# A chunked recurrent scan on one core: blocks of 12 steps instead of 8, and each step in three groups instead of two

## The chip, the cores and the metric

One core of a Trainium2 chip runs the whole program in one launch. The metric is the device time in microseconds (us). Before the change it is 4572.06 us, the median of 3 runs (4571.18 to 4579.87).

## What is computed

The program is two layers. The first begins with a recurrent scan, followed by a projection, a layer norm and a mixture of 8 experts; the second is an attention and a mixture of 16 experts. Only the scan and the projection behind it matter here. Cut to that, the reference is:

```python
x_sub = x[:, ::2]                                   # 4096 tokens -> 2048 steps, 256 channels
x_sub = x_sub * rsqrt(mean(square(x_sub), -1) + EPS) * g_norm
x_proj, gate = split(einsum('bld,ed->ble', x_sub, w_in) + b_in, 2, axis=-1)
c_sum = Cm.sum(axis=0)                              # 64 states
def step(h, xt):                                    # h: 256 channels x 64 states
    h = tanh(h * A + xt[:, :, None] * Bm)
    y = h @ c_sum + Dv * xt
    return (h, y)
h_last, ys = scan(step, h0, x_proj)
out = einsum('bld,ed->ble', ys * silu(gate), w_out) + b_out
out = repeat(out, 2, axis=1)                        # added to x, then normed
```

## The kernel before

All data are f32. The 256 channels lie as two halves (`DH` = 2) of 128 partitions.

`scan_chunks` does not run 2,048 steps one after the other. It cuts the sequence into 8 chunks (`CHUNKS`) of 256 steps (`LEN`) that run side by side, so that one step handles 8 x 64 = 512 columns (`GW`) for each half of the channels. Every chunk begins 32 steps early (`WARM`) from a state of zero; at the end the states after the lead-in are compared with the true ones (L304 to L310), and only if any differs does the program run the sequential `scan_steps`. So there are 288 steps, in blocks of `BL` = 8: 4 blocks of lead-in and 32 blocks whose outputs count.

Four engines work on a step. GpSimd (`products`, L322) makes `xb` = x * B up to four steps ahead (`RING_X`). VectorE (`steps`) makes `ha` = h * A (L267) and `u` = ha + xb (L271), both in PSUM, first for half 0 and then for half 1; each `u` waits for its own `ha`. ScalarE (L341) writes tanh(u) into `hist`, the history of states, which has two halves of one block each. When a block is complete, TensorE (`outputs`, L357) makes y = h @ c_sum: for each of the 64 states s it multiplies a diagonal 128x128 matrix `diag[:, s]` that holds c_sum[s] with `hist[..., s]`, the states s of all 8 steps, 2 halves and 8 chunks, 128 columns, 64 elements apart in the partition, and sums the 64 products in one PSUM bank. VectorE then adds y to Dv * x in place in `xpT` (`take_y`, L278).

The order is set by semaphores and by each engine's program order. On VectorE a block is: `slab` (the x columns of the next block, L256), the 8 steps, then `take_y` of the block before, which waits for `y_done`. ScalarE may write into a half of `hist` only when the products of the block that was in it are done; TensorE needs the whole block's tanh (`h_ready`) and its PSUM bank read (`y_taken`).

Ahead of the scan, `load_scan_weights` issues on SP's queue the loads of A, B, Cm and Dv, then one load of all of x (4 MB) into `k.stream` (L197), then the store of x_proj (L200), which the sequential path would need. Behind the scan, after a barrier of all engines, `project_out` loads w_out, b_out and wg on SP's queue (L514 to L516); TensorE waits for all three, then makes the projection (L588, L589); VectorE adds it to `k.stream` (L530) after a wait for x and goes on with the layer norm.

Of the kernel before, what the change touches and what calls it, by code (L numbers as in the profile page):

```python
# [5 lines left out]
P = 128  # L6
# [13 lines left out]
NS = 64  # L20
# [6 lines left out]
BL = 8  # L27
# [156 lines left out]
def load_scan_weights(nc, k, a):  # L184

    with ExitStack() as loc:
# [31 lines left out]
def scan_chunks(nc, k, a):  # L218
# [6 lines left out]
    NMAIN = LEN // BL  # L225
    NWARM = WARM // BL
    with ExitStack() as ctx:
        sb, sem = k.sbuf(ctx), k.stage_sem
        hist = sb("h_hist", [P, 2, BL, DH, GW])
        diag = sb("csum_diag", [P, NS, P])  # L230
# [9 lines left out]
        ha, u = ps[:, 3:5, :], ps[:, 5:7, :]  # L240
        block = ctx.enter_context(nc.Block())

        def ring(B):
            return (B - NWARM) % 2

        @block.vector
        def _(dve):
            dve.memset(hist[:, ring(-1), BL - 1, :, :], 0.0).then_inc(h_zero, 1)
# [3 lines left out]

            def slab(B, slot):

                src = k.xpT[:, :, bass.ds(B * BL, TP)].rearrange("p h (c l) -> p h c l", l=LEN)[:, :, :, 0:BL]
                dve.tensor_scalar(xs[:, slot, :, :, :], src, 1.0, None, ALU.mult).then_inc(xs_ready, 1)  # L256

            def steps(B, slot):
                for t in range(BL):
                    prev = hist[:, slot, t - 1] if t else hist[:, 1 - slot, BL - 1]  # L260
                    for g in range(DH):
                        n = 2 * BL * B + 2 * t + g
                        if isinstance(n, int) and n < 2:
# [9 lines left out]
            def take_y(m, bank):  # L273

                dve.wait_ge(y_done, m + 1)
                for h in range(DH):
                    cols = k.xpT[:, h, bass.ds(WARM + m * BL, TP)].rearrange("p (c l) -> p c l", l=LEN)[:, :, 0:BL]
                    last = dve.scalar_tensor_tensor(cols, cols, k.Dv[:, h:h + 1],  # L278
                                                    ps[:, 1 + bank, 0:BL * DH * CHUNKS].rearrange("p (t h c) -> p h c t", t=BL, h=DH)[:, h],
                                                    ALU.mult, ALU.add)  # L280
                last.then_inc(y_taken, 1)

            slab(0, ring(0))
            for B in range(NWARM):
                slab(B + 1, ring(B + 1))
                steps(B, ring(B))
            dve.wait_ge(k.x_saved, 16)
            slab(NWARM + 1, 1)
            steps(NWARM, 0)
            slab(NWARM + 2, 0)  # L290
            steps(NWARM + 1, 1)
            take_y(0, 0)
            with dve.Fori(1, NMAIN // 2) as i:
                slab(NWARM + 2 * i + 1, 1)
                steps(NWARM + 2 * i, 0)
                take_y(2 * i - 1, 1)
                slab(NWARM + 2 * i + 2, 0)
                steps(NWARM + 2 * i + 1, 1)
                take_y(2 * i, 0)

            dve.wait_ge(h_ready, 2 * (WARM + LEN))
            dve.wait_ge(warm_kept, 2)
# [5 lines left out]
            take_y(NMAIN - 1, 1)  # L308
# [5 lines left out]
        def _(pool):  # L314
            def products(B, slot):
                pool.wait_ge(xs_ready, B + 1)
                for t in range(BL):
                    for g in range(DH):
                        n = 2 * BL * B + 2 * t + g
                        if not isinstance(n, int) or n >= 2 * RING_X:  # L320
                            pool.wait_ge(u_ready, n - 2 * RING_X + 1)
                        pool.tensor_tensor(xb[:, t % RING_X, g, :].rearrange("p (c s) -> p c s", s=NS),  # L322
                                           xs[:, slot, g, :, t].unsqueeze(2).to_broadcast([P, CHUNKS, NS]),
                                           k.B[:, g, :].unsqueeze(1).to_broadcast([P, CHUNKS, NS]), ALU.mult).then_inc(xb_ready, 1)

            for B in range(NWARM):
                products(B, ring(B))
            with pool.Fori(0, NMAIN // 2) as i:
                products(NWARM + 2 * i, 0)
                products(NWARM + 2 * i + 1, 1)  # L330

        @block.scalar
        def _(act):
            def steps(B, slot):
                for t in range(BL):
                    for g in range(DH):
                        n = 2 * BL * B + 2 * t + g
                        act.wait_ge(u_ready, n + 1)
                        if isinstance(B, int) and B == NWARM - 1 and t == BL - 1:
# [1791 lines left out]
```

## Time and profile before

| | |
|---|---|
| median of 3 runs | 4572.06 us |
| profiled execution, its span | 4571.6 us |
| TensorE products busy | 4002.6 us (88%) |
| TensorE weight loads busy | 2578.6 us (56%) |
| VectorE busy | 3189.1 us (70%) |
| ScalarE busy | 2091.2 us (46%) |
| GpSimd busy | 859.1 us (19%) |

The profile is of one execution. The shares are means over stages with different limits: the stage of the scan lies from about 77 to 1,092 us, the projection behind it up to some 1,160 us, and attention and experts fill the rest.
### The profile page before, as it was taken

The numbers are of one execution on the slowest core, as the hardware profiler recorded it, in microseconds if no ns is written. First come the engines' busy times: TensorE is split into PE (matmuls) and PEld (weight loads), VectorE is DVE, ScalarE is ACT, GpSimd is POOL, SyncE is SP. The second block draws the span as 40 slices with busy tenths as digits, with TensorE's granted clock in tenths as the row PEclk, the third lists the DMA queues.
The fourth block names the chain that finished last, engine by engine and source line by source line (L and its number), as shares of the span: only waits on it lengthen the run. The fifth ranks groups of instructions, "written<-read, shape, count | busy, mean of one in ns | idle before, by whom it ended". The sixth has DMA issues, their size and how long they took to land. (4 is left out here: it accounts for less than half of the span.)

```text
span 4571.6 us, 69420 instructions
## 1 busy us (share of the span) xinstructions
PE 4002.6 (88%) x22362; PEld 2578.6 (56%) x22362; DVE 3189.1 (70%) x5286; ACT 2091.2 (46%) x3759; POOL 859.1 (19%) x771
## 2 busy tenths in 40 slices
PE   3399999999189975589999999999999998699997
PEld 1399999997078875423333333333333333488886
DVE  6877777775233437687777777777777762588888
ACT  2433333331044522226666666666666666233333
POOL 2766666660421224000000000000000000000000
PEclk7699999998599986769999999999999999899999
DMA  4000000000222223300000000000000000000001
GB/s 153 1 0 0 0 0 0 0 0 3 92 80 89 94 69 108 116 17 15 15 16 16 16 16 16 15 15 16 13 16 15 5 1 3 11 11 14 10 11 40
DMA packets 76425, 129.01 MB, mean 28 GB/s; under 512 B 10088, under 2 KB 57085, under 8 KB 72674
## 3 DMA queue, kind: packets, MB, share of 16 engines
q1 hardware_dynamic: 67858, 101.10, 6.4%
q0 software_dynamic: 8320, 24.81, 1.6%
q8 instruction: 132, 2.16, 0.2%
q14 instruction: 115, 0.94, 0.1%
HBM read 81.82 MB, written 44.43 MB: 28 GB/s over the span
## 5 line engine op out<-in xcount | busy, mean ns | idle before, releaser
L1559 ACT ACTIVATE probs_T<-psum 128x512 f32<-128x512 f32 (+3 forms) x2304 | 1224.7, 560 | 739.2 <-PE psum L1516 444.6
L1581 DVE TENSOR_REDUCE row_max<-psum 128x1 f32<-128x1024 f32 (+7 forms) x1280 | 1269.3, 1032 | 293.2 <-PE psum L1481 180.2
L357 PE MATMUL psum<-h_hist,csum_diag 128*128 128x128 f32 x4096 | 899.1, 397 | 131.9 <-ACT h_hist L341 131.9
L357 PEld LDWEIGHTS psum<-h_hist,csum_diag 128*128 128x128 f32 x4096 | 845.6, 207 | 185.1 <-issue 132.0
L1516 PE MATMUL psum<-q_rows,k_rows 99*128 99x512 bf16 (+3 forms) x2304 | 808.2, 368 | 61.6 <-ACT probs_T L1559 38.2
L1481 PE MATMUL psum<-k_rows,q_rows 96*128 96x512 bf16 (+3 forms) x2304 | 686.6, 377 | 61.6 <-DMA k_rows<-qk_parts 40.5
L322 POOL TENSOR_TENSOR x_times_b<-x_slab,B_sb 128x512 f32<-128x512 f32 x576 | 610.5, 1062 | 435.8 <-DVE psum L271 360.6
L1516 PEld LDWEIGHTS psum<-q_rows,k_rows 99*128 99x128 bf16 x2304 | 224.1, 100 | 811.6 <-ACT probs_T L1559 686.5
L341 ACT ACTIVATE h_hist<-psum 128x512 f32<-128x512 f32 x576 | 344.1, 597 | 658.4 <-DVE psum L271 658.4
L1533 PE MATMUL psum<-probs_T,v_head 128*32 128x512 f32 (+3 forms) x4608 | 613.5, 575 | 0.5 <-ACT probs_T L1559 0.5
L1945 POOL TENSOR_TENSOR w_part<-attn,w_part 128x768 fp32r<-128x768 f32 x17 | 31.5, 1854 | 2567.4 <-ACT w_part L1925 2074.5
L271 DVE TENSOR_TENSOR psum<-psum,x_times_b 128x512 f32<-128x512 f32 x576 | 403.0, 700 | 62.5 <-DVE psum L267 3.5
L1885 PE MATMUL psum<-x_T,w_part 128*128 128x512 f32 x1632 | 403.4, 396 | 23.6 <-POOL w_part L1945 23.6
L267 DVE TENSOR_TENSOR psum<-h_hist,psum 128x512 f32<-128x512 f32 x576 | 394.9, 686 | 0.0
L1481 PEld LDWEIGHTS psum<-k_rows,q_rows 96*128 96x128 bf16 x2304 | 208.8, 100 | 275.9 <-DVE row_max L1581 99.8
L1885 PEld LDWEIGHTS psum<-x_T,w_part 128*128 128x128 f32 x1632 | 300.2, 190 | 84.2 <-POOL w_part L1945 23.7
L1984 DVE SCALAR_TENSOR_TENSOR stream<-psum,comb,stream 128x256 f32<-128x256 f32 x544 | 236.5, 477 | 0.6 <-PE psum L1897 0.6
L1897 PE MATMUL psum<-w_part,hidden_T 128*128 128x256 f32 x1632 | 218.2, 284 | 15.5 <-DVE hidden_T L1970 15.5
L1897 PEld LDWEIGHTS psum<-w_part,hidden_T 128*128 128x128 f32 x1632 | 213.2, 191 | 30.0 <-DVE hidden_T L1970 16.9
L801 PE MATMUL psum<-xeT_part,w_part 128*128 128x512 f32 x768 | 178.8, 392 | 25.6 <-ACT hT_part L842 13.0
L812 PE MATMUL psum<-w_part,hT_part 128*128 128x256 f32 x1536 | 190.6, 284 | 0.0
L812 PEld LDWEIGHTS psum<-w_part,hT_part 128*128 128x128 f32 x1536 | 186.5, 192 | 0.6
(221 smaller groups left out, 3212.5 us busy)
## 6 DMA issues: line engine op xcount, KB each, us to landing
w_raw<-in_w SPq DMA_DIRECT2D x16, 1024.0 KB, 8.3
qk_parts<-qk_split SPq DMA_DIRECT2D x32, 384.0 KB, 3.1
q_rows<-qk_parts SPq DMA_DIRECT2D x96, 128.0 KB
k_rows<-qk_parts SPq DMA_DIRECT2D x96, 128.0 KB
inbox<-zeros SPq DMA_DIRECT2D x8, 1024.0 KB, 10.5
xe_sb<-inbox SPq DMA_DIRECT2D x8, 1024.0 KB, 6.0
outbox<-ye_sb POOLq DMA_DIRECT2D x8, 1024.0 KB, 10.3
attn<-in_w_T SPq DMA_DIRECT2D x17, 256.0 KB, 2.8
```

The lines of the kernel that those rows point to most:

```text
L267: dve.tensor_tensor(ha[:, g, :].rearrange("p (c s) -> p c s", s=NS), prev[:, g, :].rearrange("p (c s) -> p c s", s=NS), ps[:, 0, g * NS:(g ...
L271: dve.tensor_tensor(u[:, g, :], ha[:, g, :], xb[:, t % RING_X, g, :], ALU.add).then_inc(u_ready, 1)
L322: pool.tensor_tensor(xb[:, t % RING_X, g, :].rearrange("p (c s) -> p c s", s=NS), xs[:, slot, g, :, t].unsqueeze(2).to_broadcast([P, CHUNK ...
L357: last = pe.matmul(ps[:, 1 + j, 0:BL * DH * CHUNKS], diag[:, s, :], hist[:, j, :, :, :].rearrange("p t h (c s) -> p (t h) c s", s=NS)[:, : ...
L812: last = pe.matmul(ps[:, 6 + u % 2, (s % 2) * D:(s % 2 + 1) * D], hT[:, hp, t, s * P:(s + 1) * P], w2[:, wp, t, :], start=(t == 0 and n == ...
L1481: ins = pe.matmul(ps[:, bank, 0:width], q6[0:KROWS, b, i * P:(i + 1) * P], k6[0:KROWS, b, mm * CH:mm * CH + width], start=True, stop=not diag)
L1516: ins = pe.matmul(ps[:, bank, o:CH], k6[0:KROWS + NSPLIT, b, kt * P:(kt + 1) * P], q6[0:KROWS + NSPLIT, b, qc * CH + o:(qc + 1) * CH], sta ...
L1533: pe.matmul(ps[32 * g:32 * g + 32, 6, o:CH], vh[:, b if x >= 0 else (b - 1) % BUFS, kt, :], pt[:, u % RING_P, o:CH], start=(kt < 4), stop= ...
L1559: act.activation(pt[:, x % RING_P, o:CH], ps[:, 4 + x % 2, o:CH], ACT.Exp, scale=HD ** -0.5).then_inc(exped, 1)
L1581: dve.tensor_reduce(mx[:, b, i, g:g + 1], src, AX.X, ALU.max).then_inc(maxed, 1)
L1885: last = pe.matmul(ps[:, 2 * half + c % 2, :], w_part[:, b, wp, at:at + INTER], xT[:, xp, h, c * CH:(c + 1) * CH], start=(n == 0 and h == ...
L1897: last = pe.matmul(ps[:, 4 + 2 * (c % 2) + s // 2, (s % 2) * D:(s % 2 + 1) * D], hT[:, c % 2, hp, s * P:(s + 1) * P], w_part[:, b, wp, WCO ...
```

## The change

A block has 12 steps instead of 8. The 288 steps are then 24 blocks; the lead-in of 32 steps ends inside block 2 (`B0` = 2, `T0` = 8), so products are made for blocks 2 to 23, 22 blocks, and the first `take_y` uses only the last 4 steps of block 2. A product has 12 x 2 x 8 = 192 columns. The history grows by half, and to make room the diagonal matrices lie in `k.stream` during the scan. So x is no longer loaded ahead of the scan but in `project_out`, in eight pieces with a semaphore each.

A step is done in three groups instead of two: chunks 0 to 5 of half 0, chunks 0 to 5 of half 1, and chunks 6 and 7 of both halves (384, 384 and 256 columns). VectorE's order is ha0 ha1 ha2 u0 u1 u2 instead of ha0 u0 ha1 u1. `u` gets a PSUM bank for each group. GpSimd and ScalarE follow the same groups.

```diff
-BL = 8
+BL = 12
@@ load_scan_weights, sync
-            sp.dma_start(k.stream[:, :, :].rearrange("p (i j) c -> p i (j c)", j=2),
-                         a["x"].rearrange("(i p j) c -> p i (j c)", p=P, j=2)).then_inc(k.x_loaded, 16)
...
@@ scan_chunks
-    NMAIN = LEN // BL
-    NWARM = WARM // BL
+    NB = (WARM + LEN) // BL
+    B0 = WARM // BL
+    T0 = WARM % BL
+    NLOOP = 4
+    CUT = 6
+    GROUPS = ((slice(0, 1), slice(0, CUT)), (slice(1, 2), slice(0, CUT)), (slice(0, 2), slice(CUT, CHUNKS)))
+    NG = len(GROUPS)
...
-        diag = sb("csum_diag", [P, NS, P])
+        diag = k.stream[:, :, :].rearrange("p n c -> p (n c)").rearrange("p (s q) -> p s q", s=NS)
...
             def steps(B, slot):
                 for t in range(BL):
                     prev = hist[:, slot, t - 1] if t else hist[:, 1 - slot, BL - 1]
-                    for g in range(DH):
-                        n = 2 * BL * B + 2 * t + g
...
-                            dve.wait_ge(h_ready, n - 1)
-                        dve.tensor_tensor(ha[:, g, :].rearrange("p (c s) -> p c s", s=NS), prev[:, g, :].rearrange("p (c s) -> p c s", s=NS),
-                                          ps[:, 0, g * NS:(g + 1) * NS].unsqueeze(1).to_broadcast([P, CHUNKS, NS]), ALU.mult).then_inc(ha_ready, 1)
+                    for i in range(NG):
+                        n = NG * BL * B + NG * t + i
...
+                            dve.wait_ge(h_ready, n - NG + 1)
+                        dve.tensor_tensor(part(ha, i), part(prev, i), over_chunks(A, i), ALU.mult).then_inc(ha_ready, 1)
+                    for i in range(NG):
+                        n = NG * BL * B + NG * t + i
                         dve.wait_ge(xb_ready, n + 1)
                         dve.wait_ge(ha_ready, n + 1)
-                        dve.tensor_tensor(u[:, g, :], ha[:, g, :], xb[:, t % RING_X, g, :], ALU.add).then_inc(u_ready, 1)
+                        dve.tensor_tensor(u(i), part(ha, i), part(xb[:, t % RING_X], i), ALU.add).then_inc(u_ready, 1)
...
@@ scan_chunks, tensor
-            def outputs(m, j):
-                pe.wait_ge(h_ready, 2 * BL * (NWARM + m + 1))
+            def outputs(B, j):
+                pe.wait_ge(h_ready, NG * BL * (B + 1))
                 for s in range(NS):
                     last = pe.matmul(ps[:, 1 + j, 0:BL * DH * CHUNKS], diag[:, s, :],
                                      hist[:, j, :, :, :].rearrange("p t h (c s) -> p (t h) c s", s=NS)[:, :, :, s],
                                      start=(s == 0), stop=(s == NS - 1))
...
-            outputs(0, 0)
-            outputs(1, 1)
-            with pe.Fori(1, NMAIN // 2) as i:
+            for B in range(B0, NLOOP):
+                outputs(B, B % 2)
+            with pe.Fori(NLOOP // 2, NB // 2) as i:
                 for j in range(2):
-                    pe.wait_ge(y_taken, 2 * i + j - 1)
+                    pe.wait_ge(y_taken, 2 * i + j - B0 - 1)
                     outputs(2 * i + j, j)
@@ project_out, sync
-            sp.dma_start(w[:, :, :], a["w_out_T"].rearrange("(h p) e -> p h e", p=P)).then_inc(loaded, 16)
+            for g in range(NG_LN):
+                rows = slice(g * LNG // 2, (g + 1) * LNG // 2)
+                sp.dma_start(k.stream[:, :, :].rearrange("p (i j) c -> p i (j c)", j=2)[:, rows, :],
+                             a["x"].rearrange("(i p j) c -> p i (j c)", p=P, j=2)[:, rows, :]).then_inc(x_in[g], 16)
+                if g == 0:
+                    sp.dma_start(w[:, :, :], a["w_out_T"].rearrange("(h p) e -> p h e", p=P)).then_inc(loaded, 16)
             sp.dma_start(bo[:, :], a["b_out"].rearrange("(o e) -> o e", o=1)).then_inc(loaded, 16)
             sp.dma_start(wg[:, :, :], a["wg"].rearrange("(h p) e -> p h e", p=P)).then_inc(wg_in, 16)
@@ project_out, vector
-            dve.wait_ge(k.x_loaded, 16)
             for i in range(NPAIR):
+                if i * 2 % LNG == 0:
+                    dve.wait_ge(x_in[i * 2 // LNG], 16)
                 dve.wait_ge(projected, i + 1)
```

## Rows read from the trace of the kernel before

**Rows 1.** Costliest groups of the page: busy us, mean ns | idle before, releaser

```profile
L357 PE MATMUL psum<-h_hist,csum_diag 128*128 128x128 f32 x4096 | 899.1, 397 | 131.9 <-ACT h_hist L341 131.9
L357 PEld LDWEIGHTS psum<-h_hist,csum_diag 128*128 128x128 f32 x4096 | 845.6, 207 | 185.1 <-issue 132.0
L322 POOL TENSOR_TENSOR x_times_b<-x_slab,B_sb 128x512 f32<-128x512 f32 x576 | 610.5, 1062 | 435.8 <-DVE psum L271 360.6
...
L271 DVE TENSOR_TENSOR psum<-psum,x_times_b 128x512 f32<-128x512 f32 x576 | 403.0, 700 | 62.5 <-DVE psum L267 3.5
...
L267 DVE TENSOR_TENSOR psum<-h_hist,psum 128x512 f32<-128x512 f32 x576 | 394.9, 686 | 0.0
```

**Rows 2.** Stretch of products: length; busy us (instructions) PE, PEld, DVE, ACT, POOL; clock; DMA

```profile
229.00:1062.00 833.00, 833.00 (x3799) 783.47 (x3798) 632.95 (x1036) 283.82 (x475) 496.61 (x468) 1.00 0.00 0
```

**Rows 3.** List of waits in the scan: us in total, times, longest

```profile
DVE xpT L278 <- PE psum L357: 179.1, 32, 25.3
```

**Rows 4.** Timeline of VectorE in a block: start, us, instruction [idle before]

```profile
655.26 0.69 DVE L267 TENSOR_TENSOR psum<-h_hist,psum 128x512 f32<-128x512 f32 x1
656.05 0.70 DVE L271 TENSOR_TENSOR psum<-psum,x_times_b 128x512 f32<-128x512 f32 x1
656.66 0.69 DVE L267 TENSOR_TENSOR psum<-h_hist,psum 128x512 f32<-128x512 f32 x1
...
670.23 0.47 DVE L278 SCALAR_TENSOR_TENSOR xpT<-xpT,Dv_sb,psum 128x64 f32 x2 [5.09 <-PE psum L357]
```

**Rows 5.** L357 in two windows: loads' ns min/median/max, then busy and clock

```profile
L357 PEld LDWEIGHTS psum<-h_hist,csum_diag x24: 306/307/319, 192.9 to 197.9; 128*128 128x128 f32 x24
...
L357 PEld LDWEIGHTS psum<-h_hist,csum_diag x24: 206/206/206, 199.9 to 204.9; 128*128 128x128 f32 x24
...
193.00:198.00 5.00, 5.00 (x25) 5.00 (x24) 0.50 0.02 3
200.00:205.00 5.00, 5.00 (x25) 4.68 (x24) 1.00 0.00 0
```

**Rows 6.** Other full f32 products: timeline of TensorE, and groups by shape

```profile
1127.15 0.38 PE L588 MATMUL psum<-w_out_sb,gateT 128*128 128x256 f32 x1
...
1127.36 0.38 PE L588 MATMUL psum<-w_out_sb,gateT 128*128 128x256 f32 x1
...
L1543 PE MATMUL psum<-fold,o_acc 128*128 128x32 f32 x1024 | 130.6, 271 | 1.3 <-DVE o_acc L1619 1.1 <-DVE attn L1626 0.3
```

**Rows 7.** Smaller operations: timeline of VectorE, and a group of ScalarE by shape

```profile
1063.84 1.16 DVE L304 TENSOR_TENSOR seam_diff<-warm_end,h_hist 128x448 f32<-128x448 f32 x2
...
L1559 ACT ACTIVATE probs_T<-psum 128x384 f32<-128x384 f32 x128 | 62.5, 488 | 6.9 <-PE psum L1519 2.6
```

**Rows 8.** Timeline: SP's last issue, VectorE around the barrier, the first product

```profile
57.89 5.02 SPq L200 DMA_DIRECT2D x_proj<-xpT  x1
...
60.59 0.21 DVE L215 COPY csum_sb<-psum 128x64 f32<-128x64 f32 x1
63.60 0.91 DVE L248 MEMSET h_hist<- 128x1024 f32 x1 [2.79 <-PEq L186]
...
192.28 0.98 PE L357 MATMUL psum<-h_hist,csum_diag 128*128 128x128 f32 x3 [131.87 <-ACT h_hist L341]
```

**Rows 9.** DMA issues: KB each, median us from issue to landing

```profile
stream<-in_x SPq DMA_DIRECT2D x1, 4096.0 KB, 14.5
...
down_sb<-in_wq_down_T SPq DMA_DIRECT2D x1, 1024.0 KB, 6.1
...
down_sb<-in_wv_down_T SPq DMA_DIRECT2D x1, 1024.0 KB, 13.4
```

**Rows 10.** Timeline at the end of the scan and the start of `project_out`

```profile
1091.18 0.29 PE L369 MATMUL psum<-seam_count,ones 128*128 128x1 f32 x2
...
1093.95 0.38 SPq L514 DMA_DIRECT2D w_out_sb<-in_w_out_T  x1
...
1097.57 2.04 PE L588 MATMUL psum<-w_out_sb,gateT 128*128 128x256 f32 x4 [6.10 <-DMA wg_sb<-in_wg]
```

More of the change, by code:

```diff
@@ L276, in take_y @@
+            def take_y(B, bank, first=0):
+                dve.wait_ge(y_done, B - B0 + 1)
+                cols = columns(B)
                 for h in range(DH):
[L277 to L280, printed above, removed]
+                    y = ps[:, 1 + bank, 0:BL * DH * CHUNKS].rearrange("p (t h c) -> p h c t", t=BL, h=DH)[:, h, :, first:]
+                    last = dve.scalar_tensor_tensor(cols[:, h, :, first:], cols[:, h, :, first:], k.Dv[:, h:h + 1], y, ALU.mult, ALU.add)
@@ L281, in take_y @@
                 last.then_inc(y_taken, 1)
[L283 to L299, printed above, removed]
@@ L301, in _ @@
-            dve.wait_ge(h_ready, 2 * (WARM + LEN))
-            dve.wait_ge(warm_kept, 2)
+            slab(0, 0)
+            for B in range(NLOOP):
+                slab(B + 1, 1 - B % 2)
+                steps(B, B % 2)
+                if B == B0 + 1:
+                    dve.wait_ge(k.x_saved, 16)
+                    take_y(B0, B0 % 2, T0)
+            with dve.Fori(NLOOP // 2, NB // 2) as i:
+                for j in range(2):
+                    slab(2 * i + j + 1, 1 - j)
+                    steps(2 * i + j, j)
+                    take_y(2 * i + j - 1, 1 - j)
@@ L303, in _ @@
+            dve.wait_ge(h_ready, NG * (WARM + LEN))
+            dve.wait_ge(warm_kept, NG)
             for g in range(DH):
@@ L317, in products @@
                 for t in range(BL):
[L318 to L330, printed above, removed]
+                    for i in range(NG):
+                        n = NG * BL * B + NG * t + i
+                        if not isinstance(n, int) or n >= NG * RING_X:
+                            pool.wait_ge(u_ready, n - NG * RING_X + 1)
+                        halves, chunks = GROUPS[i]
+                        x = xs[:, slot, halves, chunks, t].unsqueeze(3)
+                        out = part(xb[:, t % RING_X], i)
+                        pool.tensor_tensor(out, x.to_broadcast(list(out.shape)), over_chunks(k.B, i), ALU.mult).then_inc(xb_ready, 1)
+            for B in range(2):
+                products(B, B)
+            with pool.Fori(1, NB // 2) as i:
+                for j in range(2):
+                    products(2 * i + j, j)
         @block.scalar
@@ L335, in steps @@
                 for t in range(BL):
-                    for g in range(DH):
-                        n = 2 * BL * B + 2 * t + g
+                    for i in range(NG):
+                        n = NG * BL * B + NG * t + i
                         act.wait_ge(u_ready, n + 1)
-                        if isinstance(B, int) and B == NWARM - 1 and t == BL - 1:
-                            act.activation(warm[:, g, :], u[:, g, :], ACT.Tanh).then_inc(warm_kept, 1)
-                        act.activation(hist[:, slot, t, g, :], u[:, g, :], ACT.Tanh).then_inc(h_ready, 1)
-            for B in range(NWARM + 2):
-                steps(B, ring(B))
-            with act.Fori(1, NMAIN // 2) as i:
+                        if isinstance(B, int) and B * BL + t == WARM - 1:
+                            act.activation(part(warm, i), u(i), ACT.Tanh).then_inc(warm_kept, 1)
+                        act.activation(part(hist[:, slot, t], i), u(i), ACT.Tanh).then_inc(h_ready, 1)
+            for B in range(NLOOP):
+                steps(B, B % 2)
+            with act.Fori(NLOOP // 2, NB // 2) as i:
                 for j in range(2):
-                    act.wait_ge(y_done, 2 * i + j - 1)
-                    steps(NWARM + 2 * i + j, j)
+                    act.wait_ge(y_done, 2 * i + j - B0 - 1)
+                    steps(2 * i + j, j)
         @block.tensor
@@ L507, in project_out @@
         loaded, wg_in, z_ready, projected, added = (sem("po_" + n) for n in ("loaded", "wg_in", "z", "proj", "added"))
+        x_in = [sem(f"po_x_in{g}") for g in range(NG_LN)]
         turned, copied, l_done, l_copied, scored = (sem("route_" + n) for n in ("turned", "copied", "l_done", "l_copied", "scored"))
```

30 lines of the change are left out of this document (19 added, 11 removed).

## The prediction

> **What bounds the kernel now.** The change touches the scan and the projection behind it, some 1,100 of the 4,571.6 us of the span; attention and the experts, which take the rest, are left as they are. I read the page's groups first [rows 1]: in the scan TensorE has 4,096 products and as many weight loads (L357), VectorE 576 pairs of L267 and L271. VectorE looks like the engine of a recurrence, but the stage view says otherwise [rows 2]: from 229 to 1,062 us TensorE is busy in all 833.00 us, VectorE in 633. The list of waits confirms it [rows 3]: `take_y` (L278) waits for L357 32 times, 179.1 us in all. In the timeline of one block [rows 4] VectorE goes through its steps at 0.79 us from `ha` to `u` and 0.61 us from `u` to the next `ha`, so 2.79 us a step, and then stands 5.09 us until the products of the block before are done. So two stretches have different limits: the first 40 steps, before any product can start, run at VectorE's pace; everything behind them at TensorE's, 4,096 x 219.5 ns = 899 us without a gap.
>
> **What a product costs.** This decides the case: does the 219.5 ns of a product come from its weight load or from the 128 columns that stream behind it? The two windows in [rows 5] answer it. At a granted clock of 0.50 (1.2 GHz) a weight load lasts 307 ns, at 1.00 (2.4 GHz) 206 ns. Yet the count is the same, 25 products and 24 loads in 5.00 us, at both. A product that waited for its load would have sped up with it. Nor do columns by themselves cost this: in `project_out`, with the same full f32 products and clock 1.00, two products of 256 contiguous columns start 0.21 us apart [rows 6], with a load of the same 128x128 shape in between, as many nanoseconds for twice the columns. And 1,024 f32 products of 32 columns take 130.6 us, 128 ns each [rows 6], load included. What L357 has of its own is its moving operand: `hist[..., s]` takes one element in 64 (256 bytes apart). I therefore read 219.5 ns as the time to read 128 scattered elements twice (each product here shows two records, so 4,096 for 2,048 calls), about 0.86 ns per element and pass, at a pace that does not follow TensorE's clock. The change keeps the step of 64 and reads 192.
>
> Two rules of the Trainium skill stand on opposite sides here. "Perfetto Trace Analysis", Identifying the Most-Contended Engine, takes the busy share of LDWEIGHTS as a measure of how near TensorE is to its limit. It is 94% in [rows 2] (783 of 833 us), which would make the load the price and 192 columns nearly free; that is the first rival below. "SBUF — State Buffer", Specifications (TRN2), says that full bandwidth needs at least two hits per 16-byte line; at 256 bytes there is one, which is a per-element price, and the sum would then be mine. [Rows 5] agree with the second.
>
> **The change part by part.**
>
> *Start of the scan.* The 4 MB load of x (L197) leaves the queue of `load_scan_weights`. Behind it the store of x_proj (L200) holds SP for 5.02 us, to 62.91, while VectorE's last work there ends at 60.80 (60.59 + 0.21), and VectorE goes on at 63.60 [rows 8], 0.69 us after SP. If SP is free at some 58 us, VectorE sets the barrier: 60.80 + 0.69 = 61.5, a gain of 2.1 us. Between 0 and 2.5; I take 2. The diagonal is the same 64 writes into another buffer: nothing.
>
> *The steps before the first product.* Products begin after block `B0` = 2, that is after 36 steps, not 40. A step is now six operations on 384, 384 and 256 columns, the same 2,048 columns. Without a wait an operation of 512 costs 608 ns [rows 4] and one of 448 some 540 (two of them take 1.16 us, the second ending after its 624) [rows 7], about 1.04 ns a column plus 75 ns. So 475, 475 and 342 ns, twice: 2.584 us a step. The order ha0 ha1 ha2 u0 u1 u2 removes the wait of 0.18 us (0.79 - 0.61) of each `u` for its own `ha`. Does tanh hold the next step? From the start of u0 to that of the next ha0 lie 475 + 475 + 342 = 1.29 us; u0's result (some 0.55) and an ACT operation of 384 columns (0.488) [rows 7] plus two handovers of 0.05 make 1.14. Covered by 0.15 us; the later groups have more. 36 x 2.584 = 93.0 against 40 x 2.79 = 111.6: a gain of 18.6 us. GpSimd makes three products a step instead of two. One of 512 takes 1.06 us [rows 1]. Its price for 384 and 256 is not shown: proportional it is 2.1 us a step, with no saving for size 3.2. I take it nearer the proportional end (the same columns in all), under VectorE's 2.58; at the far end the gain of 18.6 is gone.
>
> *The products.* Blocks 2 to 23 make 22 x 64 calls, 2,816 records. If the load isn't the price, 192 columns lie between two ends: a reading of one element per cycle of 1.2 GHz, the level at which the pace is already the same, with the rest of the 219.5 ns fixed (219.5 + 64 x 2 / 1.2 = 326.1 ns), and proportion (219.5 x 1.5 = 329.2). I take 327.5: 922.2 us against 898.9, **23.3 us more** (19.4 to 28.1). It is more because block 2 is computed in whole although eight of its 12 steps still belong to the lead-in (22 x 192 = 4,224 columns a state, 32 x 128 = 4,096 before). Fewer loads (2,816 for 4,096) gain nothing, since the load is hidden under the stream.
>
> *What hides the rest.* A block of products takes 41.9 us. VectorE needs 12 x 2.584 plus some 1 us for slab and `take_y`, 32 us; GpSimd 12 x 3.2 = 38 us at worst. So the regrouping, the 50% more instructions on VectorE, ScalarE and GpSimd, and ScalarE's wait for `y_done` before it may overwrite a half of the history all lie under TensorE behind step 36. If that cover goes, the first rival applies. Last `take_y`: 96 columns instead of 64, under 0.1 us.
>
> *The load of x in `project_out`.* It is now issued after the scan, in eight pieces of 512 KB: the first ahead of `w_out`, seven ahead of `b_out` and `wg`. TensorE's first product there waits for all three weights. Before, w_out was issued at 1,093.95 and TensorE started at 1,097.57 [rows 10], 3.6 us later, released by wg. Now 4.25 MB stand ahead of wg on SP's queue. The same 4 MB took 14.5 us from issue to landing, with the store of 2 MB started beside it; three loads of 1 MB issued together landed at 6.1 (first) and 13.4 us (third), one after the other, 3.65 us a MB [rows 9]. By the second rate wg lands after some 17 us (2 + 15.5), by the first after 15, without the store's share some 13.5. Against 3.6 that is **10 us later**, up to 14; 0 if the small loads overtake. VectorE's products (L524) run beside this, and its waits on x lie behind TensorE's. The pace of the stage once it has started, its granted clock included, I take as it was.
>
> The sum, against the profiled 4,571.6 us (the median is 4,572.06, 0.4 us off): - 2 - 18.6 + 23.3 + 10 = + 12.7, so **4,585 us**.
>
> **The rivals.**
>
> *The load is the price after all* (the other side). If 192 columns cost the same 219.5 ns, TensorE needs 28.1 us a block, under VectorE's 32, and VectorE becomes the bound: products begin at 192.3 [rows 8] - 2 - 18.6 = 171.7 us, 21 more blocks of steps at 31.7 us follow, and 28 us for the last block's products: the end of the scan at 865 instead of 1,091.2 [rows 10]. With the 10 us of the projection that is 216 us less: 4,356. It decides below some 250 ns a product; half the extra price (275 ns, 774 us of products) would still end 146 us earlier in the scan, near 4,437. For it speaks that loads fill 783 of 833 us [rows 2]; against it the unchanged pace at two lengths of a load [rows 5]. 13%.
>
> *The loads do not queue*: `b_out` and `wg` overtake x, and `project_out` starts as before: 4,575. For it: wg is 8 KB; against it: the order of landing in [rows 9]. 14%.
>
> *GpSimd bounds the first steps*: three operations at 1.06 us are 3.2 us a step, 36 x 3.2 = 115 us, the gain of 18.6 becomes a loss of some 3: 4,607 us. In its favour stands only that no row shows a smaller product. 8%.
>
> **How the numbers follow.** My forecast has 65%, with its own range of 4,576 to 4,598 (products 326 to 329 ns, projection 6 to 14 us, steps of up to 2.75 us). A measurement of this kernel tells some 0.2%, 9 us, from no change. Of the 65, 52 lie over 4,581 and 13 below; with GpSimd's 8 that is 0.60 for slower; the second rival's 14 and the 13 make 0.27 for same; the load's 13 is faster. The range of 8 in 10 takes in all but the first rival: its low end is the sum of the cheap ends (- 2 - 18.6 + 19.4 + 0, so 4,570), its high end GpSimd's case and a little, 4,608.
>
> **What would show it.** Right: L357 has 2,816 records about 327 ns apart, TensorE without gaps from about 172 to 1,094 us, L278 still waiting some 10 us a block, and the first product of `project_out` waiting for wg or b_out some 13 us behind SP's first issue. Steps before 172 us should be 2.6 us, with no idle time ahead of `u`. Wrong: records of L357 at 220 to 250 ns and no wait ahead of L278 (the first rival), L588 starting 4 us after the barrier (the second), VectorE waiting for L322 (the third).

## The result and the profile after

The changed kernel takes 4,583.83 us (median), the kernel before beside it 4,574.61: a ratio of 1.0022 with a 95% interval of [1.0015, 1.0029], so slower by 0.22%, or 10 us. The forecast was 4,585 and "slower by over 0.2%" at 60%; the interval begins below that mark. The profiled execution has a span of 4,584.5 us against 4,571.6, 12.9 us more. The rest of this section finds those 12.9 us; why the medians moved by less stands further down.

The costliest groups of the page of the changed kernel, which answer to [rows 1] (L369 was L357, L336 was L322, L288 was L271, L283 was L267; columns as there):

```profile
L369 PE MATMUL psum<-h_hist,stream 128*128 128x192 f32 x2816 | 918.6, 503 | 111.4 <-ACT h_hist L353 111.4
L369 PEld LDWEIGHTS psum<-h_hist,stream 128*128 128x128 f32 x2816 | 582.0, 207 | 447.6 <-issue 111.6
L336 POOL TENSOR_TENSOR x_times_b<-x_slab,B_sb 128x384 f32<-128x384 f32 (+1 forms) x864 | 639.1, 768 | 390.3 <-DVE psum L288 315.5
...
L288 DVE TENSOR_TENSOR psum<-psum,x_times_b 128x384 f32<-128x384 f32 (+1 forms) x864 | 389.6, 510 | 0.0
L283 DVE TENSOR_TENSOR psum<-h_hist,psum 128x384 f32<-128x384 f32 (+1 forms) x864 | 387.9, 508 | 0.3 <-ACT h_hist L353 0.2
```

The number of weight loads fell by a third, each still takes 207 ns, and their sum fell from 845.6 to 582.0 us. That gained nothing: the products rose from 899.1 to 918.6 us. The table of stretches shows why, first for the whole run of products, then for the stretch of [rows 2] (columns as there):

```profile
175.00:1090.00 915.00, 915.00 (x2807) 579.65 (x2807) 651.23 (x1574) 309.96 (x756) 551.16 (x744) 1.00 0.00 1
229.00:1062.00 833.00, 833.00 (x2556) 527.17 (x2555) 609.51 (x1473) 289.52 (x707) 514.90 (x696) 1.00 0.00 1
```

TensorE is busy in every microsecond of both; weight loads now fill 63% of the stretch (527 of 833 us) where they filled 94%. So the engine is as full as before with a third less load time. 918.6 / 2,816 = 326.2 ns a product, against 219.5.

VectorE in the lead-in (timeline; start, us, instruction, idle before in brackets), then at the end of a block, answering to [rows 4]:

```profile
79.34 1.35 DVE L283 TENSOR_TENSOR psum<-h_hist,psum 128x384 f32<-128x384 f32 x3
80.59 1.35 DVE L288 TENSOR_TENSOR psum<-psum,x_times_b 128x384 f32<-128x384 f32 x3
81.86 1.35 DVE L283 TENSOR_TENSOR psum<-h_hist,psum 128x384 f32<-128x384 f32 x3
...
107.07 4.59 DVE L272 TENSOR_SCALAR x_slab<-xpT 128x192 f32<-128x192 f32 x1
...
633.26 0.54 DVE L296 SCALAR_TENSOR_TENSOR xpT<-xpT,Dv_sb,psum 128x96 f32 x2 [10.76 <-PE psum L369]
```

A step takes 81.86 - 79.34 = 2.52 us, without idle time ahead of any `u`, and at the end of a block VectorE stands 10.76 us for the products, twice what it stood before: further off the bound, not nearer. The row at 107.07 is a copy of x into its slab that lasts 4.59 us; the longest of the kernel before lasted 1.81. More on it below.

The start of the scan, answering to [rows 8] (timeline of SP, VectorE and TensorE):

```profile
59.41 0.47 SPq L197 DMA_DIRECT2D x_proj<-xpT  x1
...
62.39 0.21 DVE L212 COPY csum_sb<-psum 128x64 f32<-128x64 f32 x1
63.17 0.91 DVE L262 MEMSET h_hist<- 128x1024 f32 x1 [0.56 <-PEq L186]
...
173.66 6.82 PE L369 MATMUL psum<-h_hist,stream 128*128 128x192 f32 x20 [111.45 <-ACT h_hist L353]
```

And the end of the scan with the start of `project_out`, answering to [rows 10] (L381 was L369, L607 was L588):

```profile
1092.08 0.29 PE L381 MATMUL psum<-seam_count,ones 128*128 128x1 f32 x2
...
1094.88 0.37 SPq L529 DMA_DIRECT2D stream<-in_x  x1
1095.30 1.27 SPq L532 DMA_DIRECT2D w_out_sb<-in_w_out_T  x1
1096.62 4.89 SPq L529 DMA_DIRECT2D stream<-in_x  x7
...
1110.65 2.04 PE L607 MATMUL psum<-w_out_sb,gateT 128*128 128x256 f32 x4 [18.29 <-DMA wg_sb<-in_wg]
```

From these rows the 12.9 us come apart stretch by stretch. Each stretch is the distance between two rows, before and after:

| stretch | before | after | change | predicted |
| --- | --- | --- | --- | --- |
| start to the memset of the history | 63.60 | 63.17 | - 0.4 | - 2 |
| memset to the first product | 128.68 | 110.49 | - 18.2 | - 18.6 |
| first product to the count of the seams | 898.90 | 918.42 | + 19.5 | + 23.3 |
| that to SP's first issue | 2.77 | 2.80 | 0.0 | 0 |
| SP's first issue to the first product of `project_out` | 3.62 | 15.77 | + 12.2 | + 10 |
| that to the end | 3,474.03 | 3,473.85 | - 0.2 | 0 |
| sum | | | + 12.9 | + 12.7 |

### The profile page after: what moved, and what is told of

Read it like the earlier page. It is cut to its first block and busy times, and to the rows that moved or that the text cites. A ratio compares the mean times of both kernels' runs of the same rounds, so it can differ in the third digit from the quotient of the medians.

```text
span 4584.5 us, 68977 instructions
## 1 busy us (share of the span) xinstructions
PE 4025.5 (88%) x21082; PEld 2316.7 (51%) x21082; DVE 3169.7 (69%) x5830; ACT 2101.2 (46%) x4048; POOL 887.5 (19%) x1059
## 5 line engine op out<-in xcount | busy, mean ns | idle before, releaser
L369 PE MATMUL psum<-h_hist,stream 128*128 128x192 f32 x2816 | 918.6, 503 | 111.4 <-ACT h_hist L353 111.4
L369 PEld LDWEIGHTS psum<-h_hist,stream 128*128 128x128 f32 x2816 | 582.0, 207 | 447.6 <-issue 111.6
L336 POOL TENSOR_TENSOR x_times_b<-x_slab,B_sb 128x384 f32<-128x384 f32 (+1 forms) x864 | 639.1, 768 | 390.3 <-DVE psum L288 315.5
L353 ACT ACTIVATE h_hist<-psum 128x384 f32<-128x384 f32 (+1 forms) x864 | 354.4, 453 | 627.5 <-DVE psum L288 627.5
L288 DVE TENSOR_TENSOR psum<-psum,x_times_b 128x384 f32<-128x384 f32 (+1 forms) x864 | 389.6, 510 | 0.0
L283 DVE TENSOR_TENSOR psum<-h_hist,psum 128x384 f32<-128x384 f32 (+1 forms) x864 | 387.9, 508 | 0.3 <-ACT h_hist L353 0.2
L820 PE MATMUL psum<-xeT_part,w_part 128*128 128x512 f32 x768 | 178.8, 392 | 25.5 <-ACT hT_part L861 12.9
```

The costliest lines, as they stand in the source:

```text
L283: dve.tensor_tensor(part(ha, i), part(prev, i), over_chunks(A, i), ALU.mult).then_inc(ha_ready, 1)
L288: dve.tensor_tensor(u(i), part(ha, i), part(xb[:, t % RING_X], i), ALU.add).then_inc(u_ready, 1)
L336: pool.tensor_tensor(out, x.to_broadcast(list(out.shape)), over_chunks(k.B, i), ALU.mult).then_inc(xb_ready, 1)
L369: last = pe.matmul(ps[:, 1 + j, 0:BL * DH * CHUNKS], diag[:, s, :], hist[:, j, :, :, :].rearrange("p t h (c s) -> p (t h) c s", s=NS)[:, : ...
```

## The experiments

### What a product costs (four runs)

My theory: the price of a product is the reading of its scattered operand. The rivals: it is the weight load, or simply the columns that stream. All four keep the changed kernel and its schedule and alter what L369 reads or loads; the first three so add up other elements, and their y is not the scan's.

e2_contiguous reads 192 neighbours:

```diff
-  hist[:, j, :, :, :].rearrange("p t h (c s) -> p (t h) c s", s=NS)[:, :, :, s],
+  hist[:, j, :, :, :].rearrange("p t h w -> p (t h w)")[:, s * 192:(s + 1) * 192],
```

> The changed kernel, but each of the 64 products of a block reads 192 neighbouring elements of the history instead of 192 that lie 64 apart. The sums are then over other elements, so y is not the scan's y; everything else is as it was. If a product is priced by the scattered elements that it reads, its records come about 162 ns apart (two passes of 192 columns at the pace of the 256 contiguous columns in project_out, 0.21 us), 456 us in all; TensorE then needs 21 us a block, VectorE's 12 steps of 2.5 us with slab and take_y become the bound, and the scan ends near 860 us instead of 1,092, the kernel near 4,352 us. If a product is priced by its weight load or by anything else than the distance of the elements, the records stay 326 ns apart and the time within 5 us of the changed kernel's.

e3_step2 and e4_step4 read every second and every fourth element (k = 2 below; 4 in the other):

```diff
+  hist[:, j, :, :, :].rearrange("p t h (w k) -> p (t h w) k", k=2)[:, s // 2 * 192:(s // 2 + 1) * 192, s % 2],
```

> As with neighbouring elements, but every second element is read (8 bytes apart); y is not the scan's y here either. If the price is one 16-byte line per element, two elements share a line and the records are 162 to 180 ns apart. If every step other than 1 costs the same, 326 ns. If the price is the distance of 256 bytes, 162 ns.

> Every fourth element is read (16 bytes apart); y is not the scan's y. If the price is one 16-byte line per element, no two elements share a line and the records are 326 ns apart, as in the changed kernel. If the price comes from the long distance of 256 bytes (a bank hit again and again), they are about 162 ns apart.

e5_short_load keeps the operand and loads 32 columns of weights instead of 128 (and so writes 32 partitions; `take_y` handles those alone):

```diff
-  last = pe.matmul(ps[:, 1 + j, 0:BL * DH * CHUNKS], diag[:, s, :],
+  last = pe.matmul(ps[0:32, 1 + j, 0:BL * DH * CHUNKS], diag[:, s, 0:32],
```

> The changed kernel with the weight load cut to a quarter: 32 of the 128 columns of the diagonal are loaded, so y is made for partitions 0 to 31 alone and take_y handles those alone; the other channels keep x. The 192 columns are read as in the changed kernel. If reading them is the price, the records stay 326 ns apart although the load is a quarter, and the scan ends within 3 us of 1,092 us. If the load is the price, they come closer, towards 162 ns, and the scan ends early.

One run each: 4,364.41 us with neighbours, 4,361.20 with step 2, 4,623.96 with step 4, 4,574.21 with the short load; the kernel before took 4,572.98 beside them. Stretches of e2_contiguous, the first inside a block of products, the second at its start (columns as in [rows 2]):

```profile
470.00:479.00 9.00, 9.00 (x58) 9.00 (x57) 9.00 (x23) 4.73 (x12) 8.09 (x11) 1.00 0.00 0
456.00:461.00 5.00, 4.99 (x16) 4.99 (x17) 3.30 (x9) 1.23 (x3) 2.21 (x4) 0.50 0.01 2
```

of e3_step2:

```profile
468.00:478.00 10.00, 10.00 (x61) 10.00 (x60) 10.00 (x25) 4.83 (x13) 8.80 (x13) 1.00 0.00 0
```

of e4_step4:

```profile
175.00:1090.00 915.00, 915.00 (x2693) 560.42 (x2692) 648.31 (x1567) 308.25 (x753) 547.27 (x741) 1.00 0.00 1
```

and the group of weight loads and the stretch of e5_short_load:

```profile
L369 PEld LDWEIGHTS psum<-h_hist,stream 128*32 128x32 f32 x2816 | 355.0, 126 | 667.1 <-issue 667.1
...
175.00:1090.00 915.00, 907.82 (x2808) 353.56 (x2806) 654.18 (x1579) 310.08 (x754) 549.49 (x742) 1.00 0.01 2
```

| operand of 192 | ns a product at clock 1.00 | how read |
| --- | --- | --- |
| neighbours | about 160 | 58 records touch 9.00 us |
| every 2nd | about 165 | 61 touch 10.00 us |
| every 4th | 340 | 915.00 / 2,693 |
| every 64th (the change) | 326 | 915.00 / 2,807 |
| every 64th, load of 126 ns | 323 | 907.82 / 2,808 |

The load is not the price: it fell by 80 ns and the product by 3. Those 3 ns a product are 7.4 us in the scan (from the first product to the count of the seams 911.03 us for 918.42). With a start 2.3 us earlier it ended at 1,082.44 us, not within the 3 us of 1,092 that I had expected. Nor are the columns the price: 192 neighbours take half the time. The price appears between a step of two and a step of four elements (8 and 16 bytes) and does not need the 256 bytes of the change; a step of three was not run. The Trainium skill, "SBUF — State Buffer", Specifications (TRN2), asks for two hits per 16-byte line for full bandwidth; these rows agree with it. The clock separates the two cases as well: e2's products go at 16 in 5.00 us where the granted clock is 0.50 (TensorE had stood 7.41 us before that block) and twice as fast at 1.00; the scattered ones of [rows 5] went at one pace under both.

Products at 160 ns also show what the load rival was about: with them TensorE stands waiting for ScalarE 7 to 10 us a block and VectorE is the bound. The scan then ends at 862.77 us; I had 865 for that case. So what the first rival said of cheap products is right; that the weight load makes them dear is not.

### The other terms of the sum (three runs)

e1_weights_first issues `w_out`, `b_out` and `wg` ahead of the eight pieces of x in `project_out`, all else as changed.

> The changed kernel with the loads of w_out, b_out and wg issued ahead of the eight pieces of x in project_out. If the small loads stood in the queue behind x, TensorE starts 3.6 us behind SP's first issue instead of 15.8, the stage ends 12 us earlier, and the kernel comes to 4,572 us, within 0.1% of the kernel before. If x itself is what the stage must wait for, VectorE's first additions wait for x instead and the time stays near 4,583.

Timeline of SP and TensorE there:

```profile
1093.87 0.37 SPq L527 DMA_DIRECT2D w_out_sb<-in_w_out_T  x1
...
1097.48 2.05 PE L606 MATMUL psum<-w_out_sb,gateT 128*128 128x256 f32 x4 [6.11 <-DMA wg_sb<-in_wg]
```

TensorE starts 3.61 us behind SP's first issue, as before the change, where the changed kernel needs 15.77. So the 12.2 us are the small loads queued behind 4 MB. The profiled span is 10.6 us shorter (4,573.9). The timed runs show less: 4,577.7 us, ratio 1.0012 [1.0003, 1.0021] against 1.0022 [1.0015, 1.0029], some 5 us, with intervals that overlap. Part of the gap is which execution was profiled: the one here is the fastest of its 11 (4,575.52 us), that of the changed kernel lies 2.2 us over its median. That the wait goes is shown; that the time keeps more than some 5 of the 12.2 us is not.

e6_two_groups takes the grouping back: two groups of 512 in the order ha0 u0 ha1 u1, blocks of 12 and the place of x as changed.

```diff
-    CUT = 6
-    GROUPS = ((slice(0, 1), slice(0, CUT)), (slice(1, 2), slice(0, CUT)), (slice(0, 2), slice(CUT, CHUNKS)))
+    CUT = CHUNKS
+    GROUPS = ((slice(0, 1), slice(0, CUT)), (slice(1, 2), slice(0, CUT)))
```

> The changed kernel with a step in the two groups and the order of the kernel before (ha0 u0 ha1 u1, 512 columns each); blocks of 12 and the place of x as in the changed kernel. If VectorE's pace counts only ahead of the first product, 36 steps cost 0.27 us more each (2.79 for 2.52), 10 us in all: TensorE starts near 183 us and the kernel takes some 4,593 us. If the pace counted in all 288 steps it would be 78 us more, 4,660. If the groups are worth nothing, 4,583.

It takes 4,594.40 us, ratio 1.0043 [1.0029, 1.0057]. A step is 2.80 us (L283 starts at 78.65, 81.44 and 84.24 in the rows below, two operations of L283 a step), but TensorE waits only 117.1 us for its first product against 111.4:

```profile
78.65 0.69 DVE L283 TENSOR_TENSOR psum<-h_hist,psum 128x512 f32<-128x512 f32 x1
...
81.44 0.69 DVE L283 TENSOR_TENSOR psum<-h_hist,psum 128x512 f32<-128x512 f32 x1
...
84.24 0.69 DVE L283 TENSOR_TENSOR psum<-h_hist,psum 128x512 f32<-128x512 f32 x1
...
PE psum L367 <- ACT h_hist L351: 117.1, 1, 117.1
```

36 x (2.80 - 2.52) would be 10.1 us; 5.7 are left. The difference is the slab of 4.59 us, which this kernel does not have: each of the five slabs ahead of its products takes 0.25 us. So the grouping does what it says to a step and gives almost half of it back in one instruction. That the time came out at the expected 4,593 is in part luck: TensorE starts at 176.69 us, not near 183, and in the profile 5.65 us of the difference lie behind the first product of `project_out` (3,479.50 us to the end for 3,473.85), where the two kernels are alike. The stretch of products lasts 918.42 us, as with three groups: behind step 36 the grouping costs and gains nothing.

e12_groups_alone is the other half of that: the kernel before with the three groups and nothing else (blocks of 8, x loaded early, a buffer of its own for the diagonal).

> One part of the change alone: the three groups in their new order, in blocks of 8, with the diagonal in its own buffer, x loaded ahead of the scan and the history as before. If TensorE's products of 219.5 ns stay the bound, only the 40 steps ahead of the first product gain 0.27 us each: 11 us less, 4,562 us. If the groups did nothing there either, 4,573.

It takes 4,565.75 us, ratio 0.9985 [0.9976, 0.9994]. Its group of products, the first of them in TensorE's timeline, and two rows of VectorE and GpSimd:

```profile
L372 PE MATMUL psum<-h_hist,csum_diag 128*128 128x128 f32 x4096 | 899.0, 397 | 125.5 <-ACT h_hist L356 125.5
...
183.86 2.49 PE L372 MATMUL psum<-h_hist,csum_diag 128*128 128x128 f32 x10 [125.45 <-ACT h_hist L356]
...
95.58 5.95 DVE L275 TENSOR_SCALAR x_slab<-xpT 128x128 f32<-128x128 f32 x1
...
75.35 26.10 POOL L339 TENSOR_TENSOR x_times_b<-x_slab,B_sb 128x384 f32<-128x384 f32 x36 [73.42 <-DVE x_slab L275]
```

The wait for the first product falls from 131.87 to 125.45 us, 6.4 of the 40 x 0.27 = 11 that the shorter step promises; again one slab is long, 5.95 us, and the seven slabs outside the loop take 7.5 us where they took 3.0, which is the rest. Of the three parts of the change this one is a gain by itself, small but measured; by the table of stretches the longer blocks and the move of x spend it, and more.

### Where the price goes if the products are cured (three runs)

Neighbours end the scan at 862.77 us instead of 1,092.08. A history laid out by state makes the products' operand contiguous without changing what is computed. e7_after_by_state does that to the changed kernel, e8_before_by_state to the kernel before, e9_blocks8_by_state to the kernel before with three groups; e7 also issues the weights first.

```diff
-        hist = sb("h_hist", [P, 2, BL, DH, GW])
+        hist = sb("h_hist", [P, 2, NS, BL, DH, CHUNKS])
...
-                                     hist[:, j, :, :, :].rearrange("p t h (c s) -> p (t h) c s", s=NS)[:, :, :, s],
+                                     hist[:, j, s, :, :, :].rearrange("p t h c -> p (t h c)"),
```

> The changed kernel, computing the same scan, with the history laid out by state: the 192 columns of one product are neighbours, and it is tanh that writes and the next step that reads with a step of 768 bytes; w_out, b_out and wg are loaded ahead of x. If a product's price is its scattered reading, and ScalarE and VectorE pay nothing for the step, it is the time of the kernel with contiguous products and wrong sums (4,364 us) less 12 for the order of the loads: 4,352. If the price only moves to VectorE or ScalarE (a step of 3.5 us and more instead of 2.52), the scan needs 288 x 3.5 = 1,008 us and the kernel is near 4,580 again.

> The kernel before with that layout alone: blocks of 8, two groups, 128 neighbouring columns a product. The records come 110 ns apart (108 for the load, 107 for two passes of 128 columns), 14 us a block; VectorE becomes the bound with 288 steps of 2.79 us and 36 times some 0.9 us: the scan ends near 930 us, the kernel near 4,412 us. If the step of 768 bytes costs VectorE, later.

> The kernel before with the layout by state and the three groups of the change, but blocks of 8, the diagonal in a buffer of its own and x loaded ahead of the scan as before. It shows what the groups are worth when TensorE isn't the bound: against the two groups, 288 steps of 2.52 instead of 2.79 us, 78 us less; the scan ends near 855 us, the kernel near 4,336 us. If the blocks of 12 were worth something by themselves, it would be slower than the layout in blocks of 12 by more than the loads' order explains.

4,603.74 us (ratio 1.0060 [1.0041, 1.0078]), 4,616.24 (1.0089 [1.0073, 1.0106]) and 4,591.57 (1.0032 [1.0021, 1.0044]): all slower, where 4,352, 4,412 and 4,336 were expected. Groups of e7_after_by_state, one shape a row (L286 is `ha`, L356 the tanh):

```profile
L372 PE MATMUL psum<-h_hist,stream 128*128 128x192 f32 x2816 | 511.0, 348 | 546.9 <-ACT h_hist L356 546.9
...
L286 DVE TENSOR_TENSOR psum<-h_hist,psum 128x384 f32<-128x384 f32 x576 | 452.6, 830 | 29.1 <-ACT h_hist L356 0.7
...
L356 ACT ACTIVATE h_hist<-psum 128x384 f32<-128x384 f32 x576 | 431.4, 850 | 469.9 <-DVE psum L291 469.9
```

and `ha` and tanh of the same shape in the changed kernel:

```profile
L283 DVE TENSOR_TENSOR psum<-h_hist,psum 128x384 f32<-128x384 f32 x576 | 292.4, 552 | 0.3 <-ACT h_hist L353 0.2
...
L353 ACT ACTIVATE h_hist<-psum 128x384 f32<-128x384 f32 x576 | 275.1, 491 | 627.5 <-DVE psum L288 627.5
```

The products did become cheap (511.0 us), and TensorE stands 546.9 us, 139.2 of them ahead of its first product. But `ha` and tanh, which take the states of one step, now read and write at 768 bytes from one to the next: `ha` of 384 rose from 552 to 830 ns, tanh from 491 to 850. My expectation priced only the engine that I meant to relieve. VectorE became the bound at a higher price than TensorE had been. With blocks of 8 and a step of 512 bytes it is the same: in e8 `ha` of 512 takes 1,028 ns instead of the 686 of [rows 1]. That a weight load holds products of 128 neighbours, as I had it for e8 and later for e11, no run shows: in e8 57 records touch 6.00 us at clock 1.00, about 105 ns each, under the 108 that I had given the load.

### A layout that all three can read (two runs)

In e3_step2 TensorE paid next to nothing with two elements in 16 bytes. If VectorE and ScalarE ask for no more than that, neighbours in twos are enough for all three engines. e10_chunks_inner keeps the history by state, and lets `ha`, `u`, the ring of GpSimd and the tanh run with the chunk innermost (runs of 6, and of 2 in the third group); blocks of 12, weights first.

```diff
-            return tile.rearrange("p h (c s) -> p h c s", s=NS)[:, halves, chunks, :]
+            return tile.rearrange("p h (s c) -> p h s c", s=NS)[:, halves, :, chunks]
+
+        def state(slot, t):
+            return hist[:, slot, :, t, :, :].rearrange("p s h c -> p h s c")
```

> The changed kernel, computing the same scan, with the history laid out by state and with the chunk instead of the state as the innermost index of ha, u, xb and the history: a product reads 192 neighbours, and tanh and the next step write and read runs of 6 or 2 neighbours (24 or 8 bytes). Weights are loaded ahead of x. If what made ha cost 0.78 us and tanh 0.85 us for 384 columns in the layout by state was one element per 16-byte line, runs of two and more bring them back to 0.43 and 0.49: the step is 2.52 us again, the scan ends near 862 us and the kernel near 4,350. If the long distance between runs is the price, the step stays near 3.5 us and the kernel near 4,600.

e11_chunks_inner_8 is the same on blocks of 8 with x loaded early.

> The same layout in blocks of 8, with the diagonal in its own buffer and x loaded ahead of the scan. Products of 128 columns are held by their load (111 ns), 14.3 us a block, under VectorE's 21. If blocks of 12 are worth nothing once a product reads neighbours, it is as fast as in blocks of 12 or 10 us faster (more slabs and take_y, but fewer products behind the last step): 4,335 to 4,350. If a block's fixed costs on VectorE (slab, take_y, loop) are over 1.5 us, blocks of 12 win.

e10 takes 4,405.15 us, ratio 0.9634 [0.9615, 0.9653]; e11 4,429.47, ratio 0.9686 [0.9671, 0.9701]. Both beat the two kernels of this case, and both fall short of what I expected, by some 55 us and some 80 to 95. Groups of e10 (L376 the products, L290 `ha`, L360 the tanh, L343 GpSimd's products):

```profile
L376 PE MATMUL psum<-h_hist,stream 128*128 128x192 f32 x2816 | 526.6, 355 | 336.2 <-ACT h_hist L360 336.2
...
L290 DVE TENSOR_TENSOR psum<-h_hist,psum 128x384 f32<-128x384 f32 x576 | 291.4, 548 | 0.4 <-ACT h_hist L360 0.4
...
L360 ACT ACTIVATE h_hist<-psum 128x384 f32<-128x384 f32 x576 | 276.7, 498 | 477.4 <-DVE psum L295 477.4
...
L343 POOL TENSOR_TENSOR x_times_b<-x_slab,B_sb 128x384 f32<-128x384 f32 x576 | 598.7, 1069 | 117.0 <-DVE x_slab L279 72.6 <-DVE psum L295 44.4
```

Products, `ha` and tanh are all at their low price. GpSimd is not: 1,069 ns for 384 where the changed kernel has 842. The scan ends at 922.69 us instead of the 862.77 of e2_contiguous, and a block takes 34.14 us instead of some 31.9. The timelines of GpSimd and VectorE in e10 show what sets it:

```profile
426.06 32.22 POOL L343 TENSOR_TENSOR x_times_b<-x_slab,B_sb 128x384 f32<-128x384 f32 x36 [1.93 <-DVE psum L295]
460.21 32.23 POOL L343 TENSOR_TENSOR x_times_b<-x_slab,B_sb 128x384 f32<-128x384 f32 x36 [1.93 <-DVE psum L295]
...
286.15 1.55 DVE L279 TENSOR_SCALAR x_slab<-xpT 128x192 f32 x1 [1.88 <-issue]
...
454.86 3.54 DVE L279 TENSOR_SCALAR x_slab<-xpT 128x192 f32 x1
```

and the same place in e2_contiguous:

```profile
454.77 2.22 POOL L336 TENSOR_TENSOR x_times_b<-x_slab,B_sb 128x384 f32<-128x384 f32 x3 [0.30 <-DVE psum L288]
459.77 2.22 POOL L336 TENSOR_TENSOR x_times_b<-x_slab,B_sb 128x384 f32<-128x384 f32 x3 [2.79 <-DVE psum L288]
...
457.70 0.26 DVE L272 TENSOR_SCALAR x_slab<-xpT 128x192 f32 x1 [1.78 <-issue]
```

GpSimd needs 32.2 us for the 36 products of a block, more than VectorE's own 31.0 (12 x 2.52 + 0.51 for `take_y` + 0.26), and runs them without a pause. VectorE's slab then lasts 3.54 us, or 1.55 where the loop let it begin 1.88 us later; either way it ends when GpSimd's run ends (426.06 + 32.22 = 458.28 and 454.86 + 3.54 = 458.40; for the short one 255.40 + 32.18 = 287.58 and 286.15 + 1.55 = 287.70), and GpSimd then stands 1.93 us until VectorE has taken from the ring. So of the 34.14 us, 32.2 are GpSimd's and 1.93 this exchange. In e2 GpSimd waits for VectorE after each three products, its run before the slab ends at 456.99, the slab begins at 457.70 and takes 0.26. In e11 the slab is paid 36 times instead of 24, which fits its later end of the scan (948.17 us).

## Why the prediction was right, and where its terms were off

*What a product costs* was the step that decided, and it held: the unchanged pace at two lengths of a load [rows 5] and 256 contiguous columns in 0.21 us [rows 6] ruled out the load, and e5_short_load and e2_contiguous confirmed both readings. Whoever had gone by the 94% of weight loads in [rows 2] would have forecast some 4,356. The Trainium skill, "Perfetto Trace Analysis", Identifying the Most-Contended Engine, takes that share as a measure of how near TensorE is to its limit. That is not borne out here: the share fell to 63% on a TensorE that was as full as before.

*The products*: 19.5 us, not 23.3. The term was 326.2 ns, at the low end that I had worked out as one element per cycle of 1.2 GHz (326.1), not at the 327.5 that I took between the ends; 2,816 times 1.3 ns is the 3.7 us.

*The steps before the first product*: 18.2 against 18.6, but by two errors that cancel. A step takes 2.52 us, not 2.584, so 40 x 2.79 - 36 x 2.52 = 20.9 would have been gained. Then one slab took 4.59 us. By shape, the five slabs outside the loop take 1,149 ns in the mean after, the seven before 443, as these two groups show (after, before):

```profile
L272 DVE TENSOR_SCALAR x_slab<-xpT 128x192 f32<-128x192 f32 x5 | 5.7, 1149 | 0.0
```

```profile
L256 DVE TENSOR_SCALAR x_slab<-xpT 128x128 f32<-128x128 f32 x7 | 3.0, 443 | 0.0
```

5.7 us against 3.0: 2.7 of the 20.9 go back there, and 18.2 are left. I had put 1 us for slab and `take_y` under TensorE and none in the lead-in; that is the term that was mis-sized.

*GpSimd as the bound*, the third rival, did not come true as I had put it: its products of 384 and 256 take 842 and 622 ns, 2.31 us a step under VectorE's 2.52:

```profile
L336 POOL TENSOR_TENSOR x_times_b<-x_slab,B_sb 128x384 f32<-128x384 f32 x576 | 472.8, 842 | 390.3 <-DVE psum L288 315.5 <-DVE x_slab L272 74.8
L336 POOL TENSOR_TENSOR x_times_b<-x_slab,B_sb 128x256 f32<-128x256 f32 x288 | 179.0, 622 | 0.0
```

But the distance shrank from 2.79 - 2.12 = 0.67 us a step to 0.21, so GpSimd fills its ring over 48 products without a pause, as its timeline shows:

```profile
76.75 34.79 POOL L336 TENSOR_TENSOR x_times_b<-x_slab,B_sb 128x384 f32<-128x384 f32 x48 [74.82 <-DVE x_slab L272]
```

The run ends at 111.54 us, and the long slab with it, at 111.66. The kernel before has the same thing, smaller, in rows that I had not shown: its run ends at 101.54 and its long slab at 101.63.

```profile
77.14 24.40 POOL L322 TENSOR_TENSOR x_times_b<-x_slab,B_sb 128x512 f32<-128x512 f32 x24 [75.21 <-DVE x_slab L256]
...
99.82 1.81 DVE L256 TENSOR_SCALAR x_slab<-xpT 128x128 f32<-128x128 f32 x1
```

The rival was alive in a place that I had not looked at.

*The start*: VectorE sets the barrier, as forecast, and the store holds SP for 0.47 us instead of 5.02. From SP's issue of A to the memset it is 63.17 - 57.45 = 5.7 us, where it was 63.60 - 55.41 = 8.2: a gain of 2.5. In this profile the stage ahead, which the change does not touch, ended 2.0 us later, and the absolute gain is 0.4. That is the reach of one profile; e6_two_groups, with the same start, has its memset at 60.57.

*`project_out`*: 12.2 us against 10, inside its bounds of 6 to 14, and released by `wg` as forecast. I had sized it without the store's share (13.5 us from SP's first issue); the measured 15.77 lies between the two rates that I had set aside, 15 and 17. The second rival, that the loads overtake, fell here.

*What hides the rest* held: L296 waits 10.8 us a block for the products, so the 50% more instructions cost nothing behind step 36; e6_two_groups, without them, has the same 918.42 us of products.

*The total*: that the span rose by 12.9 us and the median by 9.2 is which executions were profiled. That of the changed kernel took 4,586.07 us, 2.2 over its median. A time is some 1.6 us longer than its span (4,586.07 for 4,584.5), so that of the kernel before answers to some 4,573.2, 1.4 under its median. So it is in part luck that 4,585 came within 1.2 us of 4,583.83: the forecast put + 12.7 on 4,572, and the medians moved by 9.2 from 4,574.61.

## What to carry to other kernels

Before a matmul is called bound by its weight loads, compare its pace at two granted clocks or beside a product with a contiguous operand: here a pace that did not follow the clock, under loads that did, came from the operand's access. The cure is a layout in which every engine that touches the buffer finds neighbours; one that serves only the slowest engine hands the price on (e7 to e9 are slower, e10 is 3.7% faster). And small loads that release a stage go ahead of the large ones on their queue.

## What was not expected of the hardware

- A step of four elements costs a product more than a step of 64, 340 against 326 ns. One element per cycle of 1.2 GHz with a fixed rest gives the 326 but not the 340; what sets the difference stays open.
- VectorE and ScalarE pay for the same kind of access: 384 elements at 768 bytes from one to the next take 830 instead of 552 ns (read, `ha`) and 850 instead of 491 (written, tanh). In runs of 6 neighbours they pay next to nothing (548 and 498). In runs of 2 `ha` of 256 pays nothing (417 ns in e10 for 420 in the changed kernel), and tanh of 256 takes 410 ns for 379.
- GpSimd's broadcast product of 384 takes 842 ns with the state innermost and 1,069 with the chunk innermost.
- VectorE's copy of a slab from one SBUF tile to another takes 0.2 to 0.3 us, and 1.5 to 10.3 where GpSimd runs products without a pause; in both kernels of this case, e10 and e12 it then ends within some 0.13 us of the end of GpSimd's run (in e12 at 101.53 and 101.45; the longest, in e10, at 117.32 and 117.20). The Trainium skill, "SBUF — State Buffer", Who interferes with whom, says that such a copy can take a pair of ports that VectorE shares with GpSimd, and that the one that comes second is blocked for the whole instruction of the other. The rows agree that it is blocked, but for several instructions of GpSimd, up to its next pause, not for one. No run took GpSimd or the form of the copy away, so this cause is inferred from the ends that coincide and was not tried.
